# Two attention heads in 32 rows of the output, a projection of two blocks instead of four, and two elementwise steps on GpSimd

### What does this kernel compute?

```python
out = x_hat * gamma + beta                      # tokens: patches @ W + b, normalised
...
p = jax.nn.softplus(scores)
p = p * p
p = p * causal
attn = p / (jnp.sum(p, axis=-1, keepdims=True) + 1e-09)
out = jnp.einsum('bhqk,bhkd->bhqd', attn, v)
out = jnp.transpose(out, (0, 2, 1, 3)).reshape(b, t, c)
return jnp.einsum('btc,oc->bto', out, w_proj) + b_proj
```

### What does the change do?

The sixteen heads are laid out so that two of them share 32 rows: the value tile holds 48 columns for two heads, values, ones, values, and `weigh` takes the first 32 columns for one head and the last 32 for the other. After the scaling by the spread reciprocals, whose picking matrix is now zero on the denominators' rows, GpSimd adds the two halves (`join`), and the projection takes two blocks with a `p_w` of two blocks. The remainder of the frames (`x_lo`) is made on GpSimd instead of VectorE for all pairs but the first. The denominators are fetched with two transfers instead of one, the order of the rows of `p_w` and of the columns of `w_v` on the way in is changed to match, and GpSimd's setup has 30 steps instead of 24. The step lists of all five engines are put in a new order with new lags; of these the one of GpSimd is shown.

```diff
-            p_w = sb("p_w", [P, 4, D])
+            p_w = sb("p_w", [P, CT, D])
...
-            v = [sb(f"v{i}", [P, 2, 3, HEADS, 2 * HS]) for i in range(2)]
+            v = [sb(f"v{i}", [P, 2, 3, HEADS // 2, 3 * HS]) for i in range(2)]
...
+                def join(n, c):
+                    pool.wait_ge(attn_made, n * 4 + 2 * c + 2)
+                    pool.tensor_tensor(u[n % 2][:, c, :], u[n % 2][:, c, :], u[n % 2][:, CT + c, :],
+                                       ALU.add).then_inc(heads_joined, 1)
+                    pool.wait_ge(heads_joined, n * 2 + c + 1)
+
+                def x_lo(n, half):
+                    pool.wait_ge(xh_made, 2 * n + half + 1)
+                    need(pool, tok_done, 2 * n)
+                    cols = slice(half * (XCOLS // 2), (half + 1) * (XCOLS // 2))
+                    pool.tensor_tensor(xb[:MELS, cols], xraw[:MELS, cols], words(xa[:MELS, cols]),
+                                       ALU.subtract).then_inc(xl_made, 1)
+                    pool.wait_ge(xl_made, 2 * n + half + 1)
+
                 steps = [
-                    (2, lambda n: places(n)),
-                    (2, lambda n: lists(n, 0)),
-                    (2, lambda n: lists(n, 1)),
-                    (2, lambda n: lists(n, 2)),
+                    (0, lambda n: n and x_lo(n, 0)),
+                    (6, lambda n: lists(n, 1)),
+                    (6, lambda n: lists(n, 2)),
+                    (5, lambda n: places(n)),
+                    (3, lambda n: join(n, 0)),
+                    (3, lambda n: join(n, 1)),
+                    (0, lambda n: n and x_lo(n, 1)),
+                    (5, lambda n: lists(n, 0)),
                 ]
...
-                        act.activation(v[n % 2][first:last, b, kt, :, 0:HS],
-                                       work[b][first:last, col:col + D].rearrange("p (h d) -> p h d", h=HEADS),
+                        act.activation(v[n % 2][first:last, b, kt].rearrange("p h (s d) -> p s h d", s=3)[:, 0:3:2],
+                                       work[b][first:last, col:col + D].rearrange("p (s h d) -> p s h d", s=2, d=HS),
                                        ACT.Copy).then_inc(v_made, 1)
...
-                        act.activation(u[n % 2][:, 2 * ct + j, :], heads_out[j][:, 0:NP], ACT.Copy).then_inc(u_made, 1)
+                        act.activation(u[n % 2][:, CT * j + ct, :], heads_out[j][:, 0:NP], ACT.Copy).then_inc(u_made, 1)
...
-                act.dma_start(den[:], u[n % 2][HS:P:2 * HS, :, :]).then_inc(den_moved, 16)
+                    rows = HEADS * DEN_CUT // 2
+                    act.dma_start(den[0:rows, :], u[n % 2][HS:P:2 * HS, 0:CT, :]).then_inc(den_moved, 16)
+                    act.dma_start(den[rows:2 * rows, :], u[n % 2][0:P:2 * HS, CT:2 * CT, :]).then_inc(den_moved, 16)
...
-                        dve.tensor_tensor(u[n % 2][:, g, :], u[n % 2][:, g, :], work[g % 2][:, 0:NP], ALU.mult).then_inc(attn_made, 1)
+                        at = u[n % 2][:, CT * (g % 2) + g // 2, :]
+                        dve.tensor_tensor(at, at, work[g % 2][:, 0:NP], ALU.mult).then_inc(attn_made, 1)
...
-                        pe.wait_ge(attn_made, n * 4 + 4)
+                        pe.wait_ge(heads_joined, n * 2 + 2)
...
-                    last = products(o, [(one_rows[:, :], p_bias[:])] + [(u[n % 2][:, g, sl], p_w[:, g, :]) for g in range(4)])
+                    last = products(o, [(one_rows[:, :], p_bias[:])] + [(u[n % 2][:, c, sl], p_w[:, c, :]) for c in range(CT)])
...
-                                             values_at[:, b, kt, HT * ct + 4 * half + j, :],
+                                             values_at[:, b, kt, 4 * ct + j, HS * half:HS * half + 2 * HS],
```

More of the change, by code:

```diff
@@ L276, in audio_tower @@
             attn_made = sem("attn_made")
+            heads_joined = sem("heads_joined")
             proj_done = sem("proj_done")
@@ L411, in _ @@
                 steps = [
-                    (19, lambda n: store_h1(n, out_pairs[n])),
+                    (20, lambda n: store_h1(n, out_pairs[n])),
+                    (19, lambda n: move_rden(n)),
+                    (16, lambda n: stack(2 * n + 2)),
+                    (20, lambda n: store_tokens(n, tokens_pairs[n])),
                     (15, lambda n: load_x(n)),
-                    (18, lambda n: move_rden(n)),
-                    (19, lambda n: store_tokens(n, tokens_pairs[n])),
-                    (15, lambda n: stack(2 * n + 2)),
                 ]
@@ L446, in _ @@
                 for part in range(2):
[L447 to L450, removed]
+                    for h in range(2):
+                        for c in range(CT):
+                            a = pick_f[:, 2 * c + h].rearrange("p (j s d) -> p j s d", j=4, s=2)[:, :, h]
+                            made(pool.affine_select(out=a, in_=a, compare_op=ALU.not_equal, fill=1.0,
+                                                    base=HEADS * part + HT * h + c, pattern=[[2, 4], [0, HS]],
+                                                    channel_multiplier=-1))
                 made(pool.affine_select(out=before_f[:], in_=before_f[:], compare_op=ALU.is_gt, fill=0.0, base=0,
@@ L583, in take_v @@
                     if n == 0:
-                        act.wait_ge(pool_setup, 24)
+                        act.wait_ge(pool_setup, 30)
                     act.wait_ge(v_done, n * 2 + b + 1)
@@ L633, in _ @@
                 steps = [
+                    (5, lambda n: take_u(n, 1)),
+                    (5, lambda n: move_den(n)),
+                    (3, lambda n: guess(n, 0)),
+                    (4, lambda n: expo(n, 1)),
+                    (4, lambda n: take_v(n, 0)),
+                    (4, lambda n: expo(n, 2)),
+                    (4, lambda n: square(n, 0)),
+                    (4, lambda n: loga(n, 1)),
+                    (4, lambda n: q_hi(n, 1)),
+                    (4, lambda n: take_v(n, 1)),
@@ new lines, in _ @@
+                    (4, lambda n: loga(n, 2)),
+                    (4, lambda n: expo(n, 3)),
+                    (6, lambda n: x2t_copy(n, 0)),
+                    (4, lambda n: k_hi(n, 1)),
+                    (2, lambda n: n and x_hi(n, 1)),
+                    (4, lambda n: square(n, 1)),
+                    (3, lambda n: guess(n, 1)),
+                    (4, lambda n: square(n, 2)),
+                    (4, lambda n: loga(n, 3)),
+                    (6, lambda n: x2t_copy(n, 1)),
+                    (4, lambda n: expo(n, 4)),
@@ L634, in _ @@
+                    (3, lambda n: xt_hi(n, 0)),
+                    (3, lambda n: xt_hi(n, 1)),
+                    (4, lambda n: loga(n, 4)),
+                    (4, lambda n: square(n, 3)),
+                    (4, lambda n: expo(n, 5)),
+                    (3, lambda n: q_hi(n, 0)),
+                    (3, lambda n: k_hi(n, 0)),
+                    (4, lambda n: loga(n, 5)),
                     (4, lambda n: square(n, 4)),
+                    (4, lambda n: expo(n, 6)),
                     (4, lambda n: take_u(n, 0)),
+                    (4, lambda n: loga(n, 6)),
@@ L636, in _ @@
+                    (4, lambda n: square(n, 5)),
                     (4, lambda n: expo(n, 7)),
-                    (4, lambda n: square(n, 5)),
+                    (6, lambda n: top_exps(n)),
+                    (3, lambda n: expo(n, 0)),
+                    (4, lambda n: square(n, 6)),
                     (4, lambda n: loga(n, 7)),
[L639 to L642, removed]
@@ L653, in _ @@
[L653 to L656, removed]
-                    (1, lambda n: n and x_hi(n, 0)),
[L658 to L674, removed]
@@ L854, in divide @@
                     step, _ = chain(divide_own, 3, n, 0)
-                    dve.wait_ge(den_moved, n * 16 + 16)
+                    dve.wait_ge(den_moved, n * 32 + 32)
                     need(dve, rden_moved, 32 * n)
@@ L959, in _ @@
[L959 to L976, removed]
+                    (3, lambda n: xt_lo(n, 0)),
+                    (3, lambda n: xt_lo(n, 1)),
+                    (5, lambda n: scale_heads(n, (3,))),
@@ new lines, in _ @@
+                    (4, lambda n: soft(n, 4)),
+                    (4, lambda n: clamp(n, 5)),
+                    (3, lambda n: q_lo(n, 0)),
+                    (3, lambda n: k_lo(n, 0)),
+                    (4, lambda n: soft(n, 5)),
+                    (4, lambda n: clamp(n, 6)),
+                    (6, lambda n: top_two(n)),
+                    (4, lambda n: soft(n, 6)),
+                    (6, lambda n: weights(n)),
+                    (4, lambda n: clamp(n, 7)),
+                    (5, lambda n: residual(n)),
@@ new lines, in _ @@
+                    (3, lambda n: clamp(n, 0)),
+                    (4, lambda n: soft(n, 7)),
+                    (3, lambda n: soft(n, 0)),
+                    (5, lambda n: norm2(n)),
+                    (2, lambda n: front_a(n)),
+                    (6, lambda n: read_ranks(n)),
+                    (2, lambda n: front_b(n)),
```

(58 more changed lines are left out.)

62 lines of the change are left out of this document (4 added, 58 removed).

### What did one profiled run look like?

One profiled execution on the slowest core, in us unless ns is written; L12 is line 12 of the kernel. 1 busy time (PEld: TensorE's weight loads), 2 busy tenths in 40 slices (PEclk: granted clock), 3 DMA queues, 4 the chain that ended last, 5 costly groups with the idle time before them and its releaser, 6 DMA issues. The chain is left out here.

```text
span 1133.4 us, 26371 instructions
## 1 busy us (share of the span) xinstructions
PE 1022.3 (90%) x10720; PEld 911.5 (80%) x10720; DVE 738.2 (65%) x1928; ACT 598.5 (53%) x1062; POOL 409.9 (36%) x542
## 2 busy tenths in 40 slices
PE   2589999999999999999999998239999999999996
PEld 2577888887888888888888777229999999999996
DVE  5588787888887988898888763314453453444541
ACT  3397767767766866876776670105133242242330
POOL 6000003224413413422441334663555555545514
PEclk9799998999998999999999996669999999999998
DMA  7110211212212222121220113130233344234312
GB/s 173 46 47 27 63 52 40 75 41 50 67 44 47 64 49 66 41 76 39 48 69 21 24 20 105 28 93 15 51 89 107 35 110 118 40 113 94 65 17 34
DMA packets 78153, 68.05 MB, mean 60 GB/s; under 512 B 34607, under 2 KB 72920, under 8 KB 77872
## 3 DMA queue, kind: packets, MB, share of 16 engines
q1 hardware_dynamic: 59024, 53.13, 16.8%
q0 software_dynamic: 17408, 12.85, 8.3%
q10 hardware_dynamic: 1600, 0.38, 0.2%
HBM read 36.93 MB, written 20.01 MB: 50 GB/s over the span
## 5 line engine op out<-in xcount | busy, mean ns | idle before, releaser
L1280 POOL DMA_INDIRECT out<-y,lists x64 | 115.8, 1809 | 140.9 <-DVE y L1364 130.6
L1321 ACT ACTIVATE hh<-inner 128x468 fp32r<-128x468 f32 x128 | 72.0, 562 | 171.8 <-PE inner L1410 171.8
L504 POOL DMA_INDIRECT table<-entry,place_i x96 | 142.8, 1487 | 39.1 <-issue 25.5
L1424 PE MATMUL rows<-w2l,hh 128*117 128x256 f32 x512 | 143.7, 281 | 0.0
L597 ACT ACTIVATE probs_all<-score 128x744 f32<-128x744 f32 x128 | 100.8, 789 | 79.7 <-PE score L1132 41.9
L1355 DVE SCALAR_TENSOR_TENSOR hl<-inner,hh 128x468 fp32r<-128x468 f32 x128 | 82.6, 646 | 87.2 <-ACT hh L1321 87.2
L1127 PE MATMUL score<-qm,kh 32*128 32x116 f32 (+2 forms) x1536 | 131.2, 273 | 6.7 <-DVE probs_all L849 4.0
L849 DVE SCALAR_TENSOR_TENSOR probs_all<-score,probs_all 128x744 f32<-128x744 f32 x128 | 118.9, 930 | 25.6 <-ACT probs_all L602 21.7
L475 POOL TENSOR_TENSOR seen<-seen,hot_b 124x8 f32<-124x8 f32 x48 | 10.0, 208 | 314.5 <-DVE hot_b L930 312.0
L1127 PEld LDWEIGHTS score<-qm,kh 32*128 32x128 f32 (+1 forms) x1536 | 101.1, 169 | 27.9 <-DVE probs_all L849 13.8
L992 PE MATMUL work<-mel_wa,xa 120*124 120x256 f32 (+1 forms) x384 | 94.7, 288 | 22.3 <-DMA xb<-xa 22.3
(11 more groups left out here) (185 smaller groups left out, 2720.2 us busy)
## 6 DMA issues: line engine op xcount, KB each, us to landing
probs_all<-in_w_in SPq DMA_DIRECT2D x8, 1024.0 KB, 5.3
xraw<-in_w_out SPq DMA_DIRECT2D x8, 1024.0 KB, 8.4
out<-h SPq DMA_DIRECT2D x16, 372.0 KB
tokens<-xn SPq DMA_DIRECT2D x16, 372.0 KB
xa<-xa SPq DMA_DIRECT2D x16, 310.6 KB
xb<-xa SPq DMA_DIRECT2D x16, 310.6 KB
xraw<-in_x SPq DMA_DIRECT2D x16, 233.8 KB, 4.9
xraw<-in_x SPq DMA_DIRECT2D x16, 232.5 KB, 5.4
```

Of the source, the lines that this page charges most:

```text
L504: pool.indirect_dma_start(out=table_dram[:, :], out_offset=bass.IndirectOffsetOnAxis(ap=place_i[n % 2][:T, c, k:k + 1], axis=0), in_=entry ...
L1280: pool.indirect_dma_start(out=out[:, :], out_offset=bass.IndirectOffsetOnAxis(ap=lists_sb[b][:S, s, 0:1].bitcast(U32), axis=0), in_=y[:S, ...
L1321: act.activation(hh[a][:, t, :], inner[t % 4][:, 0:HALF], ACT.Relu).then_inc(inner_hi, 1)
L1424: last = pe.matmul(rows[s % 2][:S, 0:D], h_[:, t, at:at + S], w_[b][:, t, :], start=(k == 0), stop=(k == 3 * ITILES - 1))
```

### How fast was the old version?

| what | value |
|---|---|
| median of 3 runs | 1138.22 us (1136.89 to 1139.65) |
| the profiled execution's own time | 1135.71 us |
| its span | 1133.4 us |
| TensorE matmul busy | 1022.3 us, 90% of the span |
| weight loads busy | 911.5 us, 80% |
| VectorE busy | 738.2 us, 65% |
| ScalarE busy | 598.5 us, 53% |
| GpSimd busy | 409.9 us, 36% |
| mean granted TensorE clock | 0.945 |

### What did the forecast say?

TensorE was taken to set the attention part's pace. About 47 us of projection products would leave it, a tenth to a fifth of that lost to handovers, leaving about 39 us: 1138 - 39 = 1099 us, range 1088 to 1118 us.

### What happened to the run time?

Run time went up by 1.2%.

| what | before | after |
|---|---|---|
| median | 1138.34 us | 1152.84 us (four runs, 1149.07 to 1154.76) |
| ratio | | 1.0124, 95% interval 1.0091 to 1.0156 |
| profiled execution, its span | 1135.71 us, 1133.4 us | 1151.12 us, 1149.2 us |
| TensorE matmul busy | 1022.3 us | 1013.1 us |
| VectorE busy | 738.2 us | 743.9 us |

A forecast was written before the change was run, and what follows sets the result against it.

The forecast's parts named there:

- What leaves TensorE there should leave the end.: Attention part, sixteen pairs: TensorE sets the pace; about 47.4 us of projection products leave it, 3.0 us a pair.
- A tenth to a fifth of the 47 us lost.: Allowance for VectorE following TensorE closer and GpSimd's handovers coming in order; about 39 us of saving left.
- VectorE and ScalarE both stay under 37 us.: Per pair in the attention part: VectorE falls from 34.5 to about 32.1 us, ScalarE stays near 29.3 us.
- GpSimd's price: GpSimd gains joins at 0.95 us and remainders at 2.2 us, 6.3 us a pair, on an engine busy for 13.2 us.
- I count nothing for the join: Join between scaling and projection: no cost counted, since TensorE has other products to do meanwhile.
- The named way to the other side: Remainders and joins queue behind GpSimd's waits, holding TensorE up 4 us a pair: 64 us against 47, about 1155 us; slower 0.05.

### Why was the prediction wrong?

**The main cause.** The change came with a new order of the steps on all engines, and that order alone, with the old work in it, took 1167.9 us against 1142.0 us of the kernel before, run beside it: 26 us, or 2.3%, lost. The prediction gave the order no price; it read the diff as packing, joins and a move. The packing in turn was worth 13 us in this order where 39 were counted on. These two, 52 us, are nearly all of the 54 us between the 1099 us forecast and the 1152.8 us measured. In the new order's profile TensorE's idle time went from 1.07 to 2.45 us a pair, and its time at half clock from 2.0 to 5.2 us; a pair took 43.4 instead of 40.4 us. Of these 3.0 us, 1.4 are idle time and 1.6 the clock (half of 3.2 us). That execution was the slowest of four. Over all four the mean granted clock was 0.935, against 0.940 before; by an estimate, span x (1 - clock), 7 of the 28 us between the mean spans are the clock's and 21 are not.

**"What leaves TensorE there should leave the end."** This is the step that failed on the packing itself. TensorE was read as the pace-setter, because it was busy for 389 of 400 us. The projection's row did shrink as forecast, from 94.7 to 51.1 us (47.4 expected to go, 43.6 gone). But with the packing alone in the old order of steps, and the joins placed so that TensorE never waited for them, the kernel took 1133.8 us, 0.6% less: 8 us instead of 47. Two things took the rest. In the profile, the fastest execution of ten, a pair took 39.65 instead of 40.40 us: busy time fell by 1.6 us, and 0.9 us of new idle time took half of that back. And over the ten executions the mean granted clock was 0.923, against 0.940 before: by the same estimate 26 us came out, and the clock took 19 of them back. In the new order the packing was worth 13 us (1167.9 to 1155.3). An engine that was busy for 97% was still paced by its handovers to the others: taking work from it opened gaps.

**"A tenth to a fifth of the 47 us lost."** This allowance for handovers was far too small, and it had no term for the granted clock. In the whole change's four executions the mean clock was 0.920, against 0.938 to 0.940 before; by the estimate the clock took 92 instead of 68 to 71 us, while the rest of the span fell from 1070 to 1059 us. So the work that left did shorten the kernel, and the clock took more than that back. In the changed kernel the profile shows 0.7 and 1.3 us of idle time in two stretches of 5 us, and behind them the granted clock at 0.51 and 0.50 for 10 us; this came in every second pair, which then took 43.0 instead of 38.9 us. The pair ahead idles for 0.8 and 1.3 us in the same places and keeps its full clock, so what makes the clock fall in one pair and not in the next stays open. Before, of ten pairs six ran at 1.00 throughout, three at a mean of 0.96 and one at 0.88; after, five at 1.00 and five at 0.88. The level of 0.50 is 1.2 of 2.4 GHz. The Trainium skill, in "TensorE: Matmul & The Clock Gate", section "A second HAM failure mode: psum-queue depth-cycling", tells of another kernel, cycling through its PSUM banks, whose clock swings between its two levels because TensorE idles briefly and often between groups of matmuls. The trace agrees in part: no wait of the matmuls for VectorE was over 1.2 us between 200 and 600 us, but the same short gaps also stand in pairs at full clock.

**"VectorE and ScalarE both stay under 37 us."** This was true by busy time. VectorE's busy time stayed at 34.8 us a pair in the pairs at full clock, and was not cut to 32.1 us, because other operations got longer: an addition on 124x3, three times a pair, went from 169 to 759 ns, and the clamp of the probabilities from 540 to 633 ns. With the remainders back on VectorE the addition took 169 ns again, so GpSimd's subtractions made it longer. The clamp took 578 ns then, and 607 ns with the new order alone, so its growth is not theirs alone. The Trainium skill, in "GPSIMD Engine Reference", section "8. Key points", says that GpSimd shares its interfaces to SBUF with VectorE and contends there with VectorE's instructions that run in a two-port mode or read two inputs from SBUF. The trace agrees for two inputs: near the start an operation on 124x256 that reads two tiles, done three times, took 3.20 us beside a subtraction and 1.28 us without; whether the addition and the clamp, with one input each, ran in such a mode no row shows. Yet the move did not make the result: with the remainders back on VectorE and all else as changed, the kernel took 1.0100 of the time before, with the whole change 1.0124, and the two intervals overlap. The two kernels lose in different places: with the move a pair took 40.97 instead of 42.01 us, but the first pair's residual (the addition behind its projection) came at 130.2 instead of 119.3 us. At the start GpSimd's first subtraction ran from 32.3 to 34.6 us, and the addition on 124x3 that began at 32.9 us took until 34.6 us; TensorE's clock between 40 and 60 us was 0.53, and 0.84 with the remainders on VectorE. That VectorE's load matters even below TensorE's shows in another kernel: with the packing in the old order, 1.75 us a pair less on VectorE, with most of the remainders left out, took the time from 0.9937 to 0.9803 of the kernel before. Its rest of the span was no shorter by the estimate (1050 against 1044 us); the mean granted clock rose from 0.923 to 0.938.

**GpSimd's price and its order.** The sizes were right (2.44 us a remainder, 1.00 us a join, estimated 2.2 and 0.95). "I count nothing for the join" held too: between 200 and 600 us TensorE's waits in the changed kernel don't end at a join. The named way to the other side, waits behind GpSimd's single order, has the right kind of danger but was not what happened; that its 1155 us lies near the measured 1152.8 us is chance. When I put the joins behind all the list steps, in the old order, TensorE waited up to 4.7 us for one, its clock fell to half for nearly 20 us behind such a wait, and the kernel took 1223.8 us.

**How the parts add up.** Against the kernel before, the new order alone took 1.0228 of the time, with the packing 1.0100, and with the remainders on GpSimd too, the whole change, 1.0124; the last step is inside the intervals. So the order costs 2.3%, and the packing gives back 1.3%. This holds for the parts taken in this sequence: in the old order the packing gave 0.6%, and the remainders on GpSimd alone, behind its lists, cost 2.5% (1169.1 us); packing and remainders together in the old order were not run, so what the new order costs with the rest in place is not shown. In this sequence, from the kernel before to the whole change, the clock takes 68, 76, 89 and 92 us by the estimate, and the rest of the span is 1070, 1091, 1064 and 1059 us. By place, 13.2 of the 15.8 us between the profiled spans lie ahead of the first pair's residual. What remains open is which steps of the new order make the gaps. Putting VectorE's stretch before the spreading back in its old sequence cut the matmuls' wait there from 9.3 to 2.9 us, but the waits moved on to the scores, and the kernel took 1156.8 us.

### What carries over to other kernels?

Before a busy share is read as a limit, look at the windows between two of the same step: what the engine idles there, where, and what the granted clock did behind it. Work taken from an engine that trades results with three others comes out only as far as the handovers and the clock allow; here 8 of 47 us. A profile is one execution: compare the granted clock of all executions before two profiles are compared, or a difference of 14 us can hide in the choice of them. A new order of steps is a change by itself and should be timed without the rest, and a step put on an engine with one queue must be ordered by when its reader needs it, not by when there is room.

### What did the runs show of the hardware that was not expected?

The granted clock did not follow from a pair's gaps alone. In the changed kernel 2.0 us of idle time in 10 us, no wait of the matmuls for VectorE over 1.2 us, were followed by about 10 us at half clock; in the pair ahead, 2.1 us in the same places were not. Behind a single wait of 4.7 us in another kernel it was nearly 20 us. With less work on VectorE the packed kernel's granted clock was 0.935 to 0.940 in four executions; with the whole work it was 0.918 to 0.931 in ten. A VectorE operation of 124x3 elements that began while GpSimd subtracted ended with the subtraction: 1.77 us instead of 0.17.
